# A graph network's first layer: x ahead of the weights, an early power on GpSimd, and transposes spread over more steps

## The edit

Blocks 0 to 3 of x get four transfers of their own, ahead of those of W and b, with a semaphore of their own. GpSimd computes a power of constants after its identity matrix, then the first root, and then the maximum over partitions; VectorE computes the first four statistics before the maxima of W and b, and the first shift before the scale. In the steps 0 to 7 only every second step has a transpose; from step 8 on step s makes transpose s - 4, and the last is made in step 35. The early blocks of TensorE open four steps later, and the column sums of group 0 on VectorE and ScalarE move back.

```diff
+        def quarters_by(s):
+            return s // 2 if s < 8 else s - 4
+
         def early_blocks():
@@
-                    open_b = [b for b in range(GB) if s >= 4 * b + 5 and progress[b] < min(NB, s - 4)]
+                    open_b = [b for b in range(GB) if s >= 4 * b + 9 and progress[b] < min(NB, s - 4)]
@@ block.sync
+            for a in (0, 2, 1, 3):
+                sp.dma_start(xs[32 * a:32 * a + 32, 0:GB, :], x_q[a, :, 0:GB, :]).then_inc(sem["x_first"], 16)
             sp.dma_start(w[:, 0, :, :], wv[0]).then_inc(sem["w_loaded"], 16)
             sp.dma_start(bias_bc, b0.partition_broadcast(P)).then_inc(sem["b_loaded"], 16)
-            load_x(sp, 0, (0, 2, 1, 3))
+            for a in (0, 2, 1, 3):
+                sp.dma_start(xs[32 * a:32 * a + 32, GB:8, :], x_q[a, :, GB:8, :]).then_inc(x_loaded[0], 16)
@@ block.gpsimd
+            pool.memset(one, 1.0).then_inc(sem["one_set"], 1)
+            pool.wait_ge(sem["half_set"], 1)
+            pool.wait_ge(sem["one_set"], 1)
+            nc.gpsimd.tensor_tensor(f3[:, 0:GB], one, half[:, 0:GB], ALU.pow).then_inc(sem["power_set"], 1)
+            first_rstd(0)
             pool.wait_ge(sem["wmax_part"], 2)
             pool.partition_all_reduce(wmax[:, 0:2], wpart[:, 0:2], P, RMAX).then_inc(sem["wmax_all"], 1)
-            pool.wait_ge(sem["half_set"], 1)
-            first_rstd(0)
             pool.memset(val_hi0[:, :, D:D + 1], 1.0).then_inc(sem["ones_set"], 1)
             first_rstd(1)
-            pool.memset(one, 1.0).then_inc(sem["one_set"], 1)
@@ block.vector
-            (maxima of W and b into wpart, wmax_part)
             def stats0(t):
-                if t % 8 == 0:
+                if t == 0:
+                    dve.wait_ge(sem["x_first"], 64)
+                elif t == GB or t % 8 == 0:
                     dve.wait_ge(x_loaded[t // 8], 64)
@@
             for t in range(GB):
                 stats0(t)
+            (maxima of W and b into wpart, wmax_part)
+            shift0(0)
+            for t in range(GB, AHEAD0):
+                stats0(t)
             dve.wait_ge(sem["wmax_all"], 1)
...
             nc.vector.reciprocal(p2i[:, 0:1], p2[:, 0:1]).then_inc(sem["p2_inv"], 1)
-            shift0(0)
             dve.wait_ge(sem["p2_inv"], 1)
             nc.vector.tensor_scalar(wsc, p2i[:, 0:1], VSC, None, ALU.mult).then_inc(sem["wsc_ready"], 1)
-            for t in range(GB, AHEAD0):
-                stats0(t)
@@ the loop over steps s
-                if s < NB:
-                    transposed(s // 4, s % 4)
+                for n in range(quarters_by(s), quarters_by(s + 1)):
+                    transposed(n // 4, n % 4)
@@
-                if s in (22, 28):
-                    column_sums(0, (s - 22) // 6, GW)
+                if s in (24, 30):
+                    column_sums(0, (s - 24) // 6, GW)
@@ block.scalar
-                if 17 <= s < 33:
-                    column_sum(0, 8 + s - 17, GW)
-                if s >= 33:
-                    column_sum(0, 24 + 2 * (s - 33), GW)
-                    column_sum(0, 25 + 2 * (s - 33), GW)
+                if s >= 21:
+                    column_sum(0, 8 + s - 21, GW)
+            for t in range(24, NB):
+                column_sum(0, t, GW)
```

More of the change, by code:

```diff
@@ L26 @@
 EDGE_BITS = 63.0
-SEMS = """w_loaded w12_loaded b_loaded bias_loaded wmax_part wmax_all p2_clamped p2_masked p2_inv thr_step scaled_w wsc_ready
+SEMS = """x_first power_set w_loaded w12_loaded b_loaded bias_loaded wmax_part wmax_all p2_clamped p2_masked p2_inv thr_step scaled_w wsc_ready
 w1_high w1_low ident_zero ident_f ident_8 ones_set half_set one_set
@@ L414, in _ @@
                                base=0, pattern=[[-1, P]], channel_multiplier=1).then_inc(sem["ident_f"], 1)
-            pool.wait_ge(sem["wmax_part"], 2)
-            pool.partition_all_reduce(wmax[:, 0:2], wpart[:, 0:2], P, RMAX).then_inc(sem["wmax_all"], 1)
+            pool.memset(one, 1.0).then_inc(sem["one_set"], 1)
             pool.wait_ge(sem["half_set"], 1)
+            pool.wait_ge(sem["one_set"], 1)
+            nc.gpsimd.tensor_tensor(f3[:, 0:GB], one, half[:, 0:GB], ALU.pow).then_inc(sem["power_set"], 1)
             def first_rstd(i):
@@ L424, in _ @@
             first_rstd(0)
+            pool.wait_ge(sem["wmax_part"], 2)
+            pool.partition_all_reduce(wmax[:, 0:2], wpart[:, 0:2], P, RMAX).then_inc(sem["wmax_all"], 1)
             pool.memset(val_hi0[:, :, D:D + 1], 1.0).then_inc(sem["ones_set"], 1)
             first_rstd(1)
-            pool.memset(one, 1.0).then_inc(sem["one_set"], 1)
             pool.memset(deg, 0.0).then_inc(sem["deg_zero"], 1)
@@ L556, in _ @@
                 stats0(t)
+            dve.wait_ge(sem["w_loaded"], 16)
+            nc.vector.tensor_reduce(wpart[:, 0:1], w[:, 0, :, :], AX.XY, ALU.max,
+                                    apply_absolute_value=True).then_inc(sem["wmax_part"], 1)
+            dve.wait_ge(sem["b_loaded"], 16)
+            nc.vector.tensor_reduce(wpart[:, 1:2], bias_bc, AX.X, ALU.max,
+                                    apply_absolute_value=True).then_inc(sem["wmax_part"], 1)
+            shift0(0)
+            for t in range(GB, AHEAD0):
+                stats0(t)
             dve.wait_ge(sem["wmax_all"], 1)
```

## What the kernel has to compute

```python
# x: (4096, 256) f32, adj: (4096, 4096) f32 of zeros and ones
h = jnp.maximum(_layernorm(x, axis=-1), 0.0)          # eps 1e-5
A = (adj != 0).astype(h.dtype)
hidden = h @ W + b                                    # layer 0
x = x + A @ hidden / jnp.sum(A, axis=0)[:, None]
h = relu(layernorm(x)); x = x + relu(normalized(adj + I) @ (h @ weight))        # layer 1
h = relu(layernorm(x)); x = x + softmax(cos_sim(h @ weight) + log(adj + 1e-8)) @ (h @ weight) + bias   # layer 2
h = relu(layernorm(x)); x = x + edge_mean(h, adj)     # layer 3
```

## Where the time went without the edit

| what | value |
|---|---|
| median of three runs | 1422.64 us (1419.63 to 1424.21) |
| profiled execution | 1418.98 us, span 1417.2 us |
| TensorE matmul busy | 1364.5 us, 96% of the span |
| VectorE busy | 832.6 us, 59% |
| ScalarE busy | 532.8 us, 38% |
| GpSimd busy | 123.1 us, 9% |
| mean granted TensorE clock | 0.993 of full speed |
| moved by DMA | 141.15 MB, mean 100 GB/s |

### One profiled run, no edit

The page is one execution under the profiler, slowest core; times in us unless marked ns, Lnnn a source line. Parts: engine busy times, 40 slices in busy tenths (PEclk is TensorE's granted clock), DMA queues, the critical chain, the costliest instruction groups (busy, mean ns, idle before and its releaser), DMA issues.

```text
span 1417.2 us, 26045 instructions
## 1 busy us (share of the span) xinstructions
PE 1364.5 (96%) x10144; PEld 1023.0 (72%) x10144; DVE 832.6 (59%) x1699; ACT 532.8 (38%) x1218; POOL 123.1 (9%) x193
## 2 busy tenths in 40 slices
PE   3899999989999999999999999999999999999999
PEld 2688888854555555567777777777777777888887
DVE  4888988867333443467667767767777877000000
ACT  2586544635222222244444544544545544000000
POOL 1000000023222222210000000000000000000000
PEclk9999999999999999999999999999999999999999
DMA  9999999710111110100110110110101003223221
GB/s 253 281 279 280 397 374 382 277 64 15 60 60 47 58 60 1 60 23 17 33 42 24 31 31 24 31 41 28 31 24 38 24 23 112 84 81 94 83 86 31
DMA packets 52745, 141.15 MB, mean 100 GB/s; under 512 B 7568, under 2 KB 16784, under 8 KB 52624
## 3 DMA queue, kind: packets, MB, share of 16 engines
q1 hardware_dynamic: 50224, 137.39, 30.5%
q10 hardware_dynamic: 2400, 2.10, 0.4%
HBM read 118.49 MB, written 20.97 MB: 98 GB/s over the span
## 4 chain that ended last, share of the span: by engine, by line
PE 82%; DVE 11%; issue 2%; ACT 2%; POOL 2%; DMA 1%; SPq 0%; DVEq 0%; ACTq 0%; POOLq 0%
PE ps L1256 15%; PE ps L1257 15%; PE ps L1269 12%; PE ps L1124 7%; PE ps L1123 7%; PE ps L1161 5%; PE ps L1162 5%; PE ps L1286 4%; PE ps L1315 3%; PE ps L1305 3%; PE ps L1217 2%; DVE ring L586 2%; DMA acc<-in_adj 1%; POOL small L492 1%; PE ps L1209 1%
## 5 line engine op out<-in xcount | busy, mean ns | idle before, releaser
L1123 PE MATMUL ps<-val_hi,ring 128*128 128x257 f16 x1024 | 226.2, 273 | 0.0
L1124 PE MATMUL ps<-val_lo,ring 128*128 128x256 f16 x1024 | 226.2, 273 | 0.0
L1257 PE MATMUL ps<-acc,ring 128*128 128x256 f16 x1024 | 225.8, 273 | 0.0
L1256 PE MATMUL ps<-acc,ring 128*128 128x256 f16 x1024 | 225.8, 271 | 0.0
L1269 PE MATMUL ps<-hnt 128*128 128x512 f16 x864 | 211.0, 381 | 0.0
L1161 PE MATMUL ps<-ring,acc 128*128 128x512 fp8e4 x512 | 195.1, 381 | 3.7 <-DVE acc L720 3.6
L1162 PE MATMUL ps<-ring,acc 128*128 128x512 fp8e4 x512 | 195.1, 381 | 0.0
L586 DVE STREAM_TRANSPOSE ring<-acc 128x1024 uint8<-128x1024 uint8 x128 | 151.3, 1218 | 23.3 <-DMA acc<-in_adj 23.1
L1256 PE MATMUL ps<-val_hi,hs 128*128 128x257 f16 x576 | 157.3, 273 | 2.7 <-DVE hs L823 2.7
L1286 PE MATMUL ps<-val_hi,hs 128*128 128x257 f16 x576 | 157.2, 273 | 0.0
L1257 PE MATMUL ps<-val_lo,hs 128*128 128x256 f16 x576 | 157.0, 273 | 0.0
(11 more groups left out here) (150 smaller groups left out, 2071.8 us busy)
## 6 DMA issues: line engine op xcount, KB each, us to landing
acc<-in_adj SPq DMA_DIRECT2D x256, 256.0 KB, 7.8
ring<-at_dram SPq DMA_DIRECT2D x56, 512.0 KB, 3.9
at_dram<-ring SPq DMA_DIRECT2D x32, 512.0 KB, 9.1
ring<-at_dram SPq DMA_DIRECT2D x64, 256.0 KB, 2.9
xs<-in_x SPq DMA_DIRECT2D x16, 256.0 KB, 11.0
out<-xs ACTq DMA_DIRECT2D x14, 128.0 KB, 3.9
out<-xs SPq DMA_DIRECT2D x14, 128.0 KB, 2.9
w_all<-in_L_gnn_weight SPq DMA_DIRECT2D x2, 256.0 KB, 12.2
```

What stands on the lines that cost most here:

```text
L1123: nc.tensor.matmul(ps[:, k % 8, 0:D + 1], lhs, val_hi0[:, t, 0:D + 1], start=(t == 0), stop=False)
L1124: last = nc.tensor.matmul(ps[:, k % 8, 0:D], lhs, val_lo0[:, t, :], start=False, stop=(t == NB - 1))
L1256: nc.tensor.matmul(ps[:, bank, 0:n], lhs, hi[:, t, 0:n], start=start, stop=False)
L1257: return nc.tensor.matmul(ps[:, bank, 0:D], lhs, lo[:, t, :], start=False, stop=stop)
```

## Forecast, written ahead of the run

TensorE was taken as the limit from about 80 to 290 us, so only earlier work counts; 5.0 - 2.6 + 1.4 = 3.8 us gained gave 1418.8 us, range 1412.5 to 1423.5.

## Measured

Run time stayed within half a per cent, down by 0.49%.

The changed kernel takes 1414.66 us (1413.47 to 1417.71, six runs) against 1422.34 us for the kernel before, measured again beside it. The ratio is 0.9951, with a 95% interval of 0.9936 to 0.9966: 7.0 us faster by the ratio and 7.7 us between the medians, where 3.8 us were forecast. The profiled execution took 1414.47 us, its span 1412.6 us.

A forecast was written before the change was run, and what follows sets the result against it.

The forecast's parts named there:

- What bounds the kernel: From about 80 to 290 us: TensorE is the limit, so the end moves by what TensorE can be given earlier.
- The mechanism of the spread: At the late adj transfer, until 43.21 us: VectorE has done four transposes fewer and meets that transfer four steps later.
- The step that was mis-sized: VectorE's loop at the adj transfer, waited for 13.63 us: four transposes fewer, 4 x 1.25 = 5.0 us gained.
- The early products: TensorE at step 23: about 12 early pairs of products still to do, 24 x 0.11 = 2.6 us lost.
- The early start: Start of the kernel: first shift at about 12 us, 6.5 us earlier, of which 1.4 us survives as gain.
- The power of constants: GpSimd at the start: a root whose code has been used before helps bring the first shift to about 12 us.
- The feared slower case: GpSimd pays 8.56 us again before the second root, near 27 us, holding VectorE at step 2: about 1427 us; slower, chance 0.08.

## Afterwards

### Why the prediction was right in its direction and short in its size

The main cause of the measured 7 us is the spread of the transposes, by which VectorE makes them up to four steps later in its loop: when the late adj transfer lands, VectorE is four steps further on with its other work. The kernel before with the spread alone took 1414.06 us against 1421.92 us; with the transposes left as they were, the other parts of the change took 1420.35 us, a ratio of 0.9991 with an interval that holds 1.

- **What bounds the kernel.** The forecast said that TensorE is full from about 80 us to 290 us, and that only what it gets earlier counts. That holds: from 100 to 280 us TensorE is busy 180.00 of 180 us in the kernel before and in the changed one, and from the first update of x in the layer's epilogue to the end, eleven traces show 1120.4 to 1122.2 us.
- **The mechanism of the spread.** The forecast said that VectorE would meet the late adj transfer four steps further on. That holds. With the spread alone the first transpose of half 4, the fifth 1 MB piece of adj, ran at 44.72 us, against 43.21 and 47.12 in two traces of the kernel before, but in step 12 and not in step 8. That lateness of adj is the loss is shown without the spread: with 2 MB of adj left out of the kernel before, this transpose ran at 39.30 us, and the time fell to 1414.07 us. The same 2 MB left out of the changed kernel gave nothing (1414.97 us). The waits themselves need not shrink: the spread alone still waited 5.1 us for adj, against 6.2 and 10.8 in the kernel before.
- **The step that was mis-sized.** The forecast priced the four steps by their transposes, 4 x 1.25 = 5.0 us. A step also has a block's statistics and a block's low part, and all of it has to be done behind the landing: in the kernel before, the four steps behind the landing of half 4 take from 43.21 to 51.92 us, 8.7 us. The 13.63 us that it read as a wait are the time of the transfer; VectorE stood 1.62 us for it and 6.2 us for adj in all, so neither is the price. Less 2.6 us for the early products the 8.7 us give 6.1 us, and that is what the traces show: from the first transpose of half 4 to the first update of x in the epilogue it is 251.8 us in the kernel before and 245.7 us in the changed one. The rest of the difference is when half 4 is met. In the changed kernel it was at 46.38 us, with no wait for adj. In the trace that the forecast was made from it was at 43.21, so against it only 3.0 us were gained; in a second trace it was at 47.12, and against that the epilogue came 6.9 us earlier. The first of these executions, at 1418.98 us, lay under its median of 1422.64 us, the second took 1421.22 us. The transfers ran at 272 GB/s from 4 to 40 us in the first and at 244 in the second.
- **The early products.** 2.6 us were charged for the early pairs of products that TensorE still owes at step 23. Against the first trace of the kernel before, a lead of 5.5 us at step 22 was 4.9 at the last projection and 3.0 at the epilogue: 2.6 us, as forecast.
- **The early start.** 1.4 us were put on what survives of it, worked out from nothing, and no run shows them. Beside the spread nothing survives: the spread alone took 1414.06 us, the whole change 1414.66. Without the spread the start's 1420.35 us against 1421.92 lie within the noise. That this term made up for some of the 3.7 us that the spread's lacked is luck. The first shift (the mean's part of the normalization, for four blocks) came even earlier than forecast, at 8.39 us and not at 12, but the loop began at 20.13 us against 19.94 in the kernel before, as forecast.
- **The power of constants.** The forecast let a root whose code had been used before run early. The early root is real, at 7.34 us in place of 17.43, but by its new place ahead of the maximum: without the power of constants it still followed its input, at 7.41 us, and the kernel took 1414.70 us.
- **The feared slower case.** It was that GpSimd pays again when it goes back from the maximum to the second root, and holds VectorE at step 2. This happened, at 26.34 us against 22.51, and VectorE stood 4.25 us. The low clock came too: the granted clock was 0.50 from 20 to 30 us, against 0.90 in the kernel before. What that costs is too small for the times to show: 1414.66 us against 1414.06 with the spread alone, whose first transpose of half 4 ran 1.7 us earlier at a like rate (44.72 against 46.38 us, at 259 and 260 GB/s). Without these waits of GpSimd VectorE stands for adj: the changed kernel with a constant in place of the maximum took 1415.38 us and waited 11.2 us for adj, and its first transpose of half 4 ran at 48.29 us, at 237 GB/s.

On GpSimd's waits, the Trainium skill ("GPSIMD Engine Reference", section 2.1, "Instruction dispatch") states that the first call to a freshly loaded kernel pays an IRAM load of approximately 6 us. The traces show idle stretches that are longer: GpSimd was idle 10.41 us ahead of the maximum in the changed kernel, and 7.02 us more ahead of the next power. The profile names nothing that these two waited for, and no run shows that they are such loads.

### What to carry to other kernels

Where an engine works through a stream in lockstep with transfers that come late at the start, let its other work run ahead of the stream instead of pairing one with one. What that is worth is the whole steps that are done when the late transfer lands (8.7 us for four here), less what it puts off for later (2.6 us), and not the work that was moved (5.0 us). Before a wait is priced from one trace, look at that execution's own time beside the median and at its transfer rate. An engine that stands idle for long at the start (17 us on GpSimd here) can be worth nothing to mend while another wait ends at the same place or later.

### What the runs showed of the hardware that was not expected

- The same kernel moved 272 GB/s from 4 to 40 us in one execution and 244 in another, and the epilogue of its first layer began 3.91 us later in the second. Among the kernels that keep all transfers in the order of the kernel before or of the changed one, that stretch went at 237 to 272 GB/s. What sets the rate of an execution stays open.
- Each change of GpSimd between the power and the maximum over partitions came with an idle stretch, in both directions: in the changed kernel 10.41 us ahead of the maximum and 7.02 us ahead of the power after it, and 8.56 us ahead of that power in the kernel before. A power with no maximum ahead of it had none (0.15 us idle for the first one). With the maximum left out, every power of the first layer followed its input.
- TensorE, started at 9.5 us in the changed kernel, stood nearly idle from 20 to 30 us (0.71 us of work), and its granted clock in that stretch was 0.50, which is the level of 1.2 GHz. From 30 to 44 us the mean was 0.85, against 0.62 in the kernel before, whose VectorE had waited for adj there.
